# Bias tables beside the first image, tail loads on ScalarE's queue, and a memset behind each late indirect transfer

**Profiler page.** How to read it: one execution, slowest core, us unless ns; L and a number is a source line. 1 busy time by engine, 2 the same in 40 slices (tenths; PEclk the granted TensorE clock), 3 DMA queues, 4 the chain that set the end, 5 groups by cost and what they waited for, 6 DMA issues and landing times.

```text
span 3264.2 us, 76818 instructions
## 1 busy us (share of the span) xinstructions
PE 2561.1 (78%) x27338; PEld 1806.2 (55%) x27338; DVE 1947.2 (60%) x5091; ACT 1863.9 (57%) x3409; POOL 1778.5 (54%) x2054
## 2 busy tenths in 40 slices
PE   3888888888888888788999888989888777545460
PEld 1455555556666666566666666666665555434340
DVE  2467777777666666767666776667766655312122
ACT  1576565566776677567766777777766554212120
POOL 0335555555444444666666666666677775443336
PEclk9899999998999999899999999999998888778775
DMA  3343333433444544334334353343433344444543
GB/s 110 117 159 115 116 114 112 158 147 130 152 158 167 174 162 143 106 92 121 121 121 121 95 157 109 113 117 117 137 120 111 109 130 122 140 126 153 160 146 91
DMA packets 262426, 421.97 MB, mean 129 GB/s; under 512 B 41741, under 2 KB 141081, under 8 KB 261281
## 3 DMA queue, kind: packets, MB, share of 16 engines
q1 hardware_dynamic: 229280, 349.88, 32.3%
q0 software_dynamic: 32768, 67.17, 7.3%
HBM read 198.26 MB, written 231.22 MB: 132 GB/s over the span
## 4 chain that ended last, share of the span: by engine, by line
PE 30%; ACT 9%; issue 8%; another core or an unknown queue 4%; POOL 4%; DVE 4%; SPq 1%; DMA 1%; ACTq 0%; POOLq 0%; DVEq 0%
PE bank_m L824 6%; PE bank_m L817 4%; POOL yg L1215 2%; PE bank_to L751 2%; PE bank_s L706 2%; PE bank_s L719 2%; PE bank_s L745 1%; PE bank_s L797 1%; PE bank_s L791 1%; PE bank_to L760 1%; ACT pt_sb_a L1035 1%; ACT v_a L1020 1%; ACT L1162 1%; PE bank_s L729 1%
## 5 line engine op out<-in xcount | busy, mean ns | idle before, releaser
L1215 POOL DMA_INDIRECT yg<-y_sorted,place_i x512 | 511.9, 1000 | 434.2 <-DMA out_dram<-yg 119.7
L1205 POOL DMA_INDIRECT x_sorted<-xn_c,place_i x512 | 532.3, 1040 | 322.2 <-PE bank_s L690 121.2
L1198 POOL TENSOR_TENSOR s_sb_a<-s_sb_a,mx_a 128x512 f32<-128x512 f32 x256 | 266.9, 1043 | 614.4 <-DVE mx_a L1557 608.8
L1549 DVE TENSOR_TENSOR s_sb_a<-bank_s,bias_a 128x512 f32<-128x512 f32 x256 | 176.7, 690 | 447.9 <-PE bank_s L690 267.2
L817 PE MATMUL bank_m<-xe,wk_e 128*128 128x512 f32 x552 | 277.3, 627 | 62.8 <-ACT hid L1068 46.0
L824 PE MATMUL bank_m<-wk_e,hid 128*128 128x128 f32 x2208 | 290.8, 296 | 3.3 <-ACT hid L1068 3.3
L824 PEld LDWEIGHTS bank_m<-wk_e,hid 128*128 128x128 f32 x2208 | 285.3, 212 | 4.4 <-issue 4.3
L1198 POOL TENSOR_TENSOR s_sb_b<-s_sb_b,mx_b 128x512 f32<-128x512 f32 x256 | 269.4, 1052 | 23.8 <-DVE mx_b L1557 23.6
L1035 ACT ACTIVATE pt_sb_b<-bank_to 128x512 f32<-128x512 f32 x256 | 152.6, 596 | 207.1 <-PE bank_to L751 127.2
L1189 POOL TENSOR_TENSOR km_a<-qk_a,k_consts 128x128 f32<-128x128 f32 x512 | 207.7, 429 | 79.3 <-DVE qk_a L1401 74.7
L1068 ACT ACTIVATE hid<-bank_m,wk_e 128x512 f32<-128x512 f32 x276 | 182.3, 686 | 94.5 <-PE bank_m L817 62.3
(11 more groups left out here) (220 smaller groups left out, 6053.4 us busy)
## 6 DMA issues: line engine op xcount, KB each, us to landing
y_sorted<-t_back SPq DMA_DIRECT2D x192, 512.0 KB
wk_e<-in_w_experts_dram SPq DMA_DIRECT2D x156, 321.0 KB
y_sorted<-yo SPq DMA_DIRECT2D x170, 256.0 KB
xs<-x_sorted SPq DMA_DIRECT2D x156, 256.0 KB
t_kept<-t SPq DMA_DIRECT2D x64, 256.0 KB
t_back<-t_kept SPq DMA_DIRECT2D x32, 512.0 KB
xin<-in_x_dram SPq DMA_DIRECT2D x128, 112.0 KB
x_res<-in_x_dram SPq DMA_DIRECT2D x256, 56.0 KB
```

The source lines that it names most:

```text
L1198: pool.tensor_tensor(s[:, :, :], s[:, :, :], m[:, :, None].to_broadcast(shape), ALU.subtract).then_inc(s_sub[w], 1)
L1205: pool.indirect_dma_start(out=x_sorted[group_of[d] % XSIDES].ap(), out_offset=bass.IndirectOffsetOnAxis(ap=place_i[:, d, n:n + 1], axis=0) ...
L1215: pool.indirect_dma_start(out=yg[:, c % 2, n, :], out_offset=None, in_=y_sorted[side].ap(), in_offset=bass.IndirectOffsetOnAxis(ap=place_i ...
L1549: tt(s_sb[0][:, :, :].rearrange("p (r h) n -> p r (h n)", h=2), scores, bias_a[:, kind, :, :].rearrange("p (r h) n -> p r (h n)", h=2), AL ...
```

**Old kernel.**

| What | Value |
|---|---|
| Time, median of 3 runs | 3270.21 us (3255.96 to 3283.94) |
| The profiled execution's own time | 3266.06 us |
| Its span in the profile | 3264.2 us |
| Mean granted TensorE clock | 0.903 of full speed |
| PE busy | 2561.1 us (78%) |
| DVE busy | 1947.2 us (60%) |
| ACT busy | 1863.9 us (57%) |
| POOL (GpSimd) busy | 1778.5 us (54%) |
| DMA, mean rate | 129 GB/s |

**Computes.**

```python
# block 1: 64 windows-of-64 positions, 8 heads, on a group-normalised, rolled image
bias = 16.0 * sigmoid(relu(tbl @ cpb_w1.T + cpb_b1) @ cpb_w2.T)     # 225 positions x 8 heads
attn = qn @ kn.T * scale + bias[idx] + mask
x = x + roll(softmax(attn) @ v @ Wo.T + bo)
# block 2: windows of 128 tokens, 4 heads
t = t + (softmax(q @ k.T * SCALE + band_mask) @ v) @ Wproj + bproj   # of layernorm(t)
# block 3: top 2 of 8 experts
probs = softmax(layernorm(t) @ gate_w + gate_b)
t = t + sum(probs[e] * (gelu(xf @ W1[e] + b1[e]) @ W2[e] + b2[e]) for e in top2)
```

**Modification.** The loads are split: those for the tables come first, then the first image, then the rest. The first image's work no longer waits for the bias table; the table is unfolded on TensorE in steps 4 and 5 of pass -1, and the additions to the bias follow at the end of that pass. SyncE sends the table to its scratch ahead of the zeroing of the spare rows. In the tail the loads of a pair, from the third pair on, are issued by ScalarE. From pass 32 on a memset of 4x128 floats on each partition follows each indirect transfer on GpSimd, except for the gathers of the last group; each such memset waits for the one before it. An image's sum in the tail is placed 2.0 instead of 2.5 pairs behind the one before.

```diff
+PAUSE = 4
-PAIRS_PER_SUM = 2.5
+PAIRS_PER_SUM = 2.0
...
+        table_loads = [(tab_s, rel_table), (cw1_s, cpb_w1), (cb1_s[:], cpb_b1),
+                       (cw2_s[:], cpb_w2.rearrange("(c p) n -> p c n", p=P)), (fold_s, unfold), (k[:], consts)]
...
         def _(sp):
-            for dst, src in loads:
-                sp.dma_start(dst, src).then_inc(loaded, 16)
+            for dst, src in table_loads:
+                sp.dma_start(dst, src).then_inc(table_loaded, 16)
...
             load_image(0)
+            for dst, src in loads:
+                sp.dma_start(dst, src).then_inc(loaded, 16)
+            sp.wait_ge(setup, RELS)
+            sp.dma_start(scratch.ap(), rel_s).then_inc(bias_io, 16)
+            sp.wait_ge(bias_io, 16)
+            unfolded = bass.AP(scratch, 0, [[1, WS], [REL, HA * REL], [1, WS]])
+            sp.dma_start(unf_s, unfolded).then_inc(bias_io, 16)
             sp.wait_ge(blank, 1)
...
-            sp.wait_ge(setup, 9)
-            sp.dma_start(scratch.ap(), rel_s).then_inc(bias_io, 16)
...
             for n, u in enumerate(tail):
-                if n + 2 < len(tail):
-                    load_pair(tail[n + 2])
                 store_pair(u)
...
         def _(pe):
-            pe.wait_ge(ready, 3)
...
+                if n == 0:
+                    pe.wait_ge(rows_split, SPLIT)
+                    pe.wait_ge(setup, BIASED)
...
+                if t == 4 and i == -1:
+                    unfold_table(range(0, WS // 2))
...
+                if t == 5 and i == -1:
+                    unfold_table(range(WS // 2, WS))
...
         def _(act):
...
                 if n + 1 < len(tail):
                     slots_copy(pairs[tail[n + 1]], tail_banks[(n + 1) % 4])
+                if n >= 0 and n + 2 < len(tail):
+                    load_pair(act, tail[n + 2])
...
         def _(pool):
+            pauses = itertools.count()
+
+            def apart():
+
+                n = next(pauses)
+                after(pool, paused, n)
+                pool.memset(xin[:, 0:PAUSE, :], 0.0).then_inc(paused, 1)
...
                     if t >= 5 and on(d):
                         scatter(d, 4 * (t - 5) + k)
+                        if i >= IMAGES:
+                            apart()
...
             for i in range(-1, PASSES):
+                if i == IMAGES:
+                    pool.wait_ge(xt_a_ready, IMAGES)
...
             for c in range(first_tail_sum, IMAGES):
                 for k in range(TOP * TILES):
                     gather(c, k)
+                    if group_of[c] < len(GROUPS) - 1:
+                        apart()
...
         def _(dve):
...
             for i in range(-1, PASSES):
                 for t in range(TILES):
                     step(i, t)
+                    if i == -1 and t == 5:
+                        output_rows()
+                if i == -1:
+                    window_bias()
```

More of the change, by code:

```diff
@@ L3 @@
 import concourse.bass as bass
+import itertools
 import numpy as np
@@ L334, in hybrid_kernel @@
         tail_banks = (bank_m[:, :, :], bank_s[:, 0:2, :], bank_s[:, 2:4, :], bank_to[:, :, :])
-        loaded = sem("loaded")
+        loaded, table_loaded = sem("loaded"), sem("table_loaded")
         setup = sem("setup")
+        scale_capped, rows_split = sem("scale_capped"), sem("rows_split")
         setup_act = sem("setup_act")
+        paused = sem("paused")
         blank, zeroed = sem("blank"), sem("zeroed")
@@ L437, in hybrid_kernel @@
         block = ctx.enter_context(nc.Block())
-        loads = [(k[:], consts), (tab_s, rel_table), (fold_s, unfold), (wq_s[:], wq),
-                 (wk_s[:], wk), (wv_s[:], wv), (wo_s[:], wo),
+        table_loads = [(tab_s, rel_table), (cw1_s, cpb_w1), (cb1_s[:], cpb_b1),
+                       (cw2_s[:], cpb_w2.rearrange("(c p) n -> p c n", p=P)), (fold_s, unfold), (k[:], consts)]
+        loads = [(wq_s[:], wq), (wk_s[:], wk), (wv_s[:], wv), (wo_s[:], wo),
                  (wqkv_s[:], w_qkv), (wp_s[:], w_proj), (gw_s[:], gate_w),
@@ L443, in hybrid_kernel, with load_pair @@
                  (row_b, b_proj.to_broadcast([P, P])), (bo_s, bo.to_broadcast([P, P])),
-                 (gb_s[:], gate_b.to_broadcast([P, E])), (cw1_s, cpb_w1), (cb1_s[:], cpb_b1),
-                 (cw2_s[:], cpb_w2.rearrange("(c p) n -> p c n", p=P))]
+                 (gb_s[:], gate_b.to_broadcast([P, E]))]
+        RELS, UNFOLDED, BIASED, SPLIT = 7, 8, 9, 17
+        def load_pair(eng, u):
+            pair = pairs[u]
+            side, tiles = pair.group % XSIDES, table[pair.group % 2]
+            if u == 0 or pairs[u - 1].group != pair.group:
+                eng.wait_ge(tabled, TABLE_STEPS * (pair.group + 1))
+                eng.wait_ge(scattered, 16 * TOP * TILES * (last_image[pair.group] + 1))
+                eng.wait_ge(zeroed, 16 * (SPARE_DMAS + E * pair.group))
+                zeros = x_sorted[side].ap()[E * REGION:E * REGION + SLOTS, :].rearrange("(p j) d -> p (j d)", p=P)
+                for e in range(E):
+                    row = eng.value_load(tiles[0:1, 2 * MAX_TILES + e:2 * MAX_TILES + e + 1],
+                                        min_val=0, max_val=BUFFER - SLOTS)
+                    rows = x_sorted[side].ap()[bass.ds(row, SLOTS), :].rearrange("(p j) d -> p (j d)", p=P)
+                    eng.dma_start(rows, zeros).then_inc(zeroed, 16)
+                eng.wait_ge(zeroed, 16 * (SPARE_DMAS + E * (pair.group + 1)))
+            for m, q, kth in pair.members:
+                b = buffer_of(q)[0]
+                after(eng, yo_ready, q - (3 if q < TAIL_FIRST else 5))
+                if b >= 4:
+                    eng.wait_ge(s_ready[0], IMAGES * TILES)
+                    eng.wait_ge(km_ready, IMAGES * TILES)
+                row = eng.value_load(tiles[0:1, kth:kth + 1], min_val=0, max_val=BUFFER - SLOTS)
+                expert = eng.value_load(tiles[0:1, MAX_TILES + kth:MAX_TILES + kth + 1], min_val=0, max_val=E - 1)
+                rows = x_sorted[side].ap()[bass.ds(row, SLOTS), :].rearrange("(p j) d -> p (j d)", p=P)
+                eng.dma_start(xs_b[b], rows).then_inc(tile_in[b], 16)
+                weights = w_experts[bass.ds(expert, 1), :, :].rearrange("e p n -> (e p) n")
+                eng.dma_start(wk_b[b], weights).then_inc(tile_in[b], 16)
@@ L464, in load_residual @@
                                      x_rolled[a, r, c0:c1, tiles, :]).then_inc(xr_in[h], 16)
[L466 to L492, removed]
             def store_pair(u):
@@ L543, in _ @@
                                  zero).then_inc(zeroed, 16)
-            sp.wait_ge(setup, 9)
-            sp.dma_start(scratch.ap(), rel_s).then_inc(bias_io, 16)
-            sp.wait_ge(bias_io, 16)
-            unfolded = bass.AP(scratch, 0, [[1, WS], [REL, HA * REL], [1, WS]])
-            sp.dma_start(unf_s, unfolded).then_inc(bias_io, 16)
             for i in range(-1, PASSES):
@@ L559, in _ @@
                 if here[1] is not None:
-                    load_pair(here[1])
+                    load_pair(sp, here[1])
                 if on(f + 1):
@@ L572, in _ @@
                 if here[2] is not None:
-                    load_pair(here[2])
+                    load_pair(sp, here[2])
                 if on(a):
@@ L582, in _ @@
                 if following is not None:
-                    load_pair(following)
+                    load_pair(sp, following)
                 if on(c):
@@ L593, in _ @@
             for u in tail[0:2]:
-                load_pair(u)
+                load_pair(sp, u)
             bring_back(first_tail_sum)
             for n, u in enumerate(tail):
-                if n + 2 < len(tail):
-                    load_pair(tail[n + 2])
                 store_pair(u)
@@ L612, in _ @@
             mm, tr = pe.matmul, pe.transpose
-            pe.wait_ge(loaded, 16 * len(loads))
+            pe.wait_ge(table_loaded, 16 * len(table_loads))
             for c in range(CH):
@@ L619, in _, with unfold_table @@
             for c in range(CH):
-                last = mm(S[2][0:HA, 0:REL * REL], cw2_s[:, c, :], hid_s[:, c, :], start=(c == 0), stop=(c == CH - 1))
+                last = mm(O[0:HA, 0:REL * REL], cw2_s[:, c, :], hid_s[:, c, :], start=(c == 0), stop=(c == CH - 1))
             last.then_inc(setup, 1)
[L623 to L629, removed]
-            pe.wait_ge(ready, 3)
+            pe.wait_ge(loaded, 16 * len(loads))
+            mm(T[:, 0:P], cols[:, 2:3].to_broadcast([P, P]), wo_s[:], start=True, stop=True).then_inc(rows_split, 1)
+            def unfold_table(rows):
+                pe.wait_ge(bias_io, 32)
+                for py in rows:
+                    last = mm(bank_m[:, 0, :].rearrange("p (h n) -> p h n", h=HA), fold_s[:, py * P:py * P + P],
+                              unf_s.rearrange("p (h y) w -> p h (y w)", h=HA)[:, :, py * WS:py * WS + WTOK],
+                              start=(py == 0), stop=(py == WS - 1))
+                if rows[-1] == WS - 1:
+                    last.then_inc(setup, 1)
```

(64 more changed lines are left out.)

**Effect.** Run time went down by 2.6%.

The changed kernel takes 3186.28 us (median of 4 runs, 3179.84 to 3191.09) beside 3269.12 us for the kernel before on the same chip: a ratio of 0.974, 95% interval 0.9705 to 0.9776, or 83 us less.

The account below looks back on a forecast made before the run. The prediction took one chain through the bias table to bound the start, and holes rather than work to show in the tail's chain of waits. Sum: 3270 - 28 - 40 - 10 + 15 = 3207 us, range 3155 to 3255.

Parts of the forecast that it names:

- The start: First image: transposes at about 16 us instead of 56.14 us, no longer waiting for the bias table; 28 of 40 us kept.
- The holes: Tail: pauses breaking GpSimd's run of indirect transfers give back half of two holes (47.44 and 32.83 us), 40 us.
- The price of the pauses: GpSimd: some 200 pauses of about 0.5 us, 100 us against 218.1 us idle; 15 us charged for passes 32 to 34.
- The last 85 us without matmuls: End of the run: this stretch, with 55.96 us of GpSimd, keeps its unpaused transfers.
- The loads on ScalarE's queue: Tail: moving loads off SyncE, where they queue behind stores, gives perhaps 10 us of the other waits.
- The other side: Tail: holes not GpSimd's doing, half its added 100 us plus 10 us of loads land on the end: 3302 us; slower 0.10.

**Why the prediction was right in sum, and where its terms were off.**

The forecast was 3207 us, from 3155 to 3255 us, and faster by over 1% as the likeliest; measured were 3186.28 us. The main cause of the gain is the pauses: with the loads left on SyncE, the kernel took 3235.15 us without them and 3184.91 us with them, on one chip, 50.2 us apart. What they end are holes of up to 47.44 us in which TensorE, ScalarE and VectorE stood still beside an unbroken run of GpSimd's indirect transfers. The changed start brings most of the rest: the start without pauses and without the moved loads took 3235.15 us, 26.6 us less than the kernel before on that chip (3261.75 us). It was partly luck that the sum came so close: the holes less the price of the pauses gave 25 us more than forecast, the loads 10 us less.

- **The start, forecast 28 us: the size was right.** The first transposes, put at about 16 us, start at 15.44 us. The first window scores come 36.4 us earlier in the trace of the whole change (83.08 to 46.65 us). With the changed start alone, 26.6 us arrived in the time (ratio 0.9913, 0.9883 to 0.9943, which is 19 to 38 us); in its trace the lead was 33.3 us at the first window scores and 25.9 us at the last.
- **The holes, forecast 40 us for half of two of them, less 15 us for the pauses: the mechanism was right, the term was too small.** The net is 50.2 us, not 25 us. The two holes picked (47.44 and 32.83 us) were the longest of many: time in which the chain of waits shows no engine at work ("issue" and "another core or an unknown queue") made up 255 us of it from 2600 us on, and 73 us in the changed kernel. That they come from GpSimd's runs was a supposition in the forecast. It is shown by the kernel with the pauses taken out, which has a hole of 51.96 us that opens 15 us into a run of 48 transfers, and by the kernel with memsets of one column in their place, which leave the transfers 1.25 us apart: it has a hole of 46.30 us and takes 3235.32 us, beside 3262.15 us for the kernel before on its chip.
- **The price of the pauses, forecast 15 us in passes 32 to 34: wrong in place.** The 248 memsets took 134.6 us of GpSimd, where about 100 us were expected. From the last window scores to the last band scores, a stretch in which the pauses begin, the trace shows 130.6 us with pauses and 125.1 us without, the loads on SyncE in both: about 5 us. The larger price is paid at the end. TensorE is done 128 us earlier (about 3172 to about 3044 us) and the span ends 86 us earlier, because GpSimd, with transfers 1.66 us apart instead of 1.25 us, has become the limit: gathers and memsets are 62.6% of the chain.
- **The last 85 us without matmuls, forecast to keep their unpaused transfers: the step failed.** The last group's transfers are unpaused as before, but paused gathers of earlier images now lie behind the last matmul too: GpSimd has 68 instructions in the last 85 us instead of 56, and the stretch without matmuls grew from about 92 to about 134 us.
- **The loads on ScalarE's queue, forecast 10 us: no gain.** Moved back to SyncE with the pauses kept, the time was 3184.91 us (0.9758, 0.9727 to 0.9789, beside 0.974, 0.9705 to 0.9776, for the whole change). Without the pauses, moving them is worth 2.7 us. The waits behind SyncE were a consequence: in the kernel before, from 2900 us on, its queue waited 49.4 us and 13.2 us for VectorE's sums and 55.4 us (29.2 and 26.2) for VectorE's expert results. GpSimd's 119.7 us behind stored images are gone from its waits with the pauses, loads on SyncE or not; with the changed start alone, 110.8 us of them stay.
- **The other side, 3302 us, rested on the holes not being GpSimd's doing.** Taking the pauses out of the changed kernel brought the time up to 3232.47 us and the hole back, so that condition does not hold.

What stays open is by what path the runs of transfers stop the other engines. In the first of the two holes picked (47.44 us from 2837 us on) the DMA engines were busy for 0.21 of the time, so it is not their bandwidth that ran out; and the one-column memset rules out that an instruction between the transfers is enough.

A late refill of instructions would be a candidate. The profile has one instruction packet in the 40 us of the first hole. In the kernel without pauses it has none from 2836 to 2880 us, and yet VectorE went on at 2866.97 us, ScalarE at 2868.46 us and TensorE at 2869.29 us, which speaks against the refill. The Trainium skill's page "Runtime: NRT & Kernel Launch", section "Instruction fetch mechanics", has each sequencer (the part of an engine that reads its instructions) refill them through a DMA queue of its own, at a cost that is mostly hidden. By that rule a stop of tens of microseconds is not expected. What does hold the engines up, no run here shows.

The share of the 2.0 instead of 2.5 pairs per sum was not tried by itself; it is in the changed kernel and in every variant of it that was run, and so in the 26.6 us put down to the start.

**What to carry to other kernels.**

Where several engines idle at once with "issue" in the profile and the profile shows no operand missing, look at what another engine does without a break at that time; here it was GpSimd issuing indirect transfers 1.25 us apart. Space them: 1.44 us apart was enough to keep every wait on the chain below 12 us, while a gap behind every eighth transfer, or a gap filled with a tiny instruction that does not move the transfers apart, brought next to nothing. Then look at the engine that is paced, for the end may come to hang on it: here the stretch behind the last matmul grew from about 92 to about 134 us.

**What the runs showed of the hardware that was not expected.**

Beside a run of indirect transfers on GpSimd the queue instructions of SyncE are slow, too. In the kernel before, the line that computes a store's address (line 504; columns are minimum/median/maximum in ns) shows

```profile
L504 SPq FUSED_REGOPS  x42: 152/152/700, 2791.1 to 3173.4; - x42
L504 SPq SEQ_ASSERT  x42: 3/18/709, 2791.3 to 3173.6; - x42
```

and in the changed kernel the same two are

```profile
L509 SPq FUSED_REGOPS  x42: 152/152/164, 2767.3 to 3077.0; - x42
L509 SPq SEQ_ASSERT  x42: 18/18/18, 2767.5 to 3077.2; - x42
```

SEQ_ASSERT is a check of a register, and neither kind names a tile that it reads or writes. The check, 18 ns in the median, took up to 709 ns in the kernel before, up to 702 ns in the changed kernel with its pauses taken out and up to 701 ns with transfers 1.44 us apart; with 1.66 us between their starts it took 18 ns all 42 times. What makes it wait is as open as the holes are.
